# Group norm, 2-D DCT and residual: transfers of one group instead of pairs, partition sums later, mean taken off ahead of the residual

### What does this kernel compute?

```python
def reference(x):                      # x: (16, 256, 128, 128) float32
    def _gn(v, G=32, eps=1e-5):        # group norm, 8 channels a group
        B_, C_, H_, W_ = v.shape
        g = v.reshape(B_, G, C_ // G, H_, W_)
        m = jnp.mean(g, axis=(2, 3, 4), keepdims=True)
        s = jnp.var(g, axis=(2, 3, 4), keepdims=True)
        return ((g - m) / jnp.sqrt(s + eps)).reshape(v.shape)
    def _L0_conv_ref(x):               # 2-D DCT of each 128x128 image
        y = jnp.einsum('bchw,vw->bchv', x, dct_filter(128))
        return jnp.einsum('bchv,kh->bckv', y, dct_filter(128))
    return x + _L0_conv_ref(_gn(x))
```

### What does the change do?

Every load and store moves one group (512 KB), with a semaphore for each of the 32 slots; group g + 28 is loaded right behind the store of group g. The mean's share is taken off x's corner values group by group, after GpSimd's low part of the same group and ahead of the residual; the store waits for the residual alone. The last group's residual and store are made in two halves of four images each. The chain of a batch starts 7 groups ahead instead of 5, statistics run 15 groups ahead instead of 13, and TensorE's two sums stand 3 and 5 groups behind the chain's start instead of 2 and 3; one more batch at the start has its chain in the quick form.

```diff
@@ -33,7 +33,6 @@
 BANK = 512
 EPS = 1e-5
 
-PAIR = 2
 BATCH = 8
 RING = 32
 LOAD_AHEAD = 28
@@ -42,24 +41,23 @@
 SPLIT_RING = 3
 STAGE2_LAG = 2
 RESIDUAL_LAG = 2
-MEAN_LAG = RESIDUAL_LAG + 2
 T_GAIN = 64.0
 D_GAIN = 64.0
 
 
 FIRST_BATCHES = (BATCH // 2, BATCH // 2)
-FIRST_CHAINS = (-4, 0, 5)
+FIRST_CHAINS = (-4, 0, 5, 11)
 QUICK_PLACES = {(0, 2): [0], (1, 0): [1, 2, 3, 4], (1, 2): [5, 6, 7, 8], (2, 0): [9], (2, 1): [10, 11, 12, 13, 14]}
-CHAIN_PLACES = {(0, 2): [0], (1, 1): [1, 2], (1, 2): [3, 4], (2, 1): [5, 6, 7, 8], (3, 1): [9], (3, 2): [10, 11, 12],
-                (4, 0): [13, 14]}
+CHAIN_PLACES = {(0, 2): [0], (2, 1): [1, 2], (2, 2): [3, 4], (4, 1): [5, 6, 7, 8], (5, 2): [9], (6, 0): [10, 11, 12],
+                (6, 2): [13, 14]}
 FIRST_STATS = {-4: (0, 4), -3: (4, 5), -2: (5, 6), -1: (6, 6), 0: (6, 8), 1: (8, 9), 2: (9, 11), 3: (11, 13), 4: (13, 15),
-               5: (15, 17), 6: (17, 18), 7: (18, 20), 8: (20, 22), 9: (22, 23), 10: (23, 24)}
-TOTAL_PLACES = (2, 3)
-ROOT_PLACE = 4
-FIRST_ROOTS = (0, 3, 8)
-CHAIN_AHEAD = 5
+               5: (15, 17), 6: (17, 18), 7: (18, 20), 8: (20, 22), 9: (22, 23), 10: (23, 24), 11: (24, 25), 12: (25, 27),
+               13: (27, 28), 14: (28, 30), 15: (30, 31), 16: (31, 32)}
+TOTAL_PLACES = (3, 5)
+ROOT_PLACE = 6
+FIRST_ROOTS = (0, 3, 8, 14)
+CHAIN_AHEAD = 7
 STATS_AHEAD = CHAIN_AHEAD + BATCH
-SINGLE_LOADS = 4
 CHAIN = 15
 RATES = 4
 
@@ -87,8 +85,8 @@
     assert sum(sizes) == groups
     starts = [sum(sizes[:m]) for m in range(len(sizes))]
     batch_of = [m for m in range(len(sizes)) for _ in range(sizes[m])]
-    pairs_in = x.rearrange("b (q c) h w -> (b q) h c w", c=PAIR * IMAGES)
-    pairs_out = out.rearrange("b (q c) h w -> (b q) h c w", c=PAIR * IMAGES)
+    groups_in = x.rearrange("b (q c) h w -> (b q) h c w", c=IMAGES)
+    groups_out = out.rearrange("b (q c) h w -> (b q) h c w", c=IMAGES)
     dc_of_ones = float(dct_rows(P)[0].astype(np.float64).sum() ** 2)
 
     with ExitStack() as ctx:
@@ -128,9 +126,8 @@
         total_of_means, total_of_spreads, half_var, slack, rstd, var, dev_ps = chain_banks(
             psum("chain_ps", [P, BANK]), parts)
 
-        loaded = [sem(f"loaded{i}") for i in range(RING // PAIR)]
-        stored = [sem(f"stored{i}") for i in range(RING // PAIR)]
-        first_loaded = [sem(f"first_loaded{i}") for i in range(SINGLE_LOADS)]
+        loaded = [sem(f"loaded{i}") for i in range(RING)]
+        stored = [sem(f"stored{i}") for i in range(RING)]
         dct_loaded = sem("dct_loaded")
         bn_done = sem("bn_done")
         chain_done = sem("chain_done")
@@ -145,7 +142,9 @@
         tl_done = sem("tl_done")
         y_done = sem("y_done")
         added = sem("added")
-        out_done = sem("out_done")
+        mean_off = sem("mean_off")
+        y_first_half = sem("y_first_half")
+        last_half = sem("last_half")
 
         block = ctx.enter_context(nc.Block())
 
@@ -159,10 +158,7 @@
             return g // RING
 
         def arrival(g):
-            if g < SINGLE_LOADS:
-                return first_loaded[g], 16
-            s = slot(g)
-            return loaded[s // PAIR], (turn(g) + (1 if s >= SINGLE_LOADS else 0)) * 16
+            return loaded[slot(g)], (turn(g) + 1) * 16
 
         def place_in_batch(g):
             m = batch_of[g]
@@ -176,44 +172,36 @@
         @block.sync
         def _(sp):
             def load(g):
-                s = slot(g) // PAIR
+                s = slot(g)
                 if inside(g - RING):
                     sp.wait_ge(stored[s], turn(g) * 16)
                 sp.dma_start(
-                    x_ring[:, s * PAIR:(s + 1) * PAIR, :].rearrange("p g (i w) -> p (g i) w", w=P),
-                    pairs_in[g // PAIR],
+                    x_ring[:, s, :].rearrange("p (i w) -> p i w", w=P),
+                    groups_in[g],
                 ).then_inc(loaded[s], 16)
 
-            def store(g):
-                s = slot(g) // PAIR
-                sp.wait_ge(out_done, g // PAIR + 1)
+            def store(g, first=0, images=IMAGES):
+                s = slot(g)
+                if first + images < IMAGES:
+                    sp.wait_ge(last_half, 1)
+                else:
+                    sp.wait_ge(added, g + 1)
                 sp.dma_start(
-                    pairs_out[g // PAIR],
-                    x_ring[:, s * PAIR:(s + 1) * PAIR, :].rearrange("p g (i w) -> p (g i) w", w=P),
+                    groups_out[g][:, first:first + images, :],
+                    x_ring[:, s, first * P:(first + images) * P].rearrange("p (i w) -> p i w", w=P),
                 ).then_inc(stored[s], 16)
 
-            def step(g):
-                if g % PAIR == PAIR - 1:
-                    if inside(g):
-                        store(g)
-                    ahead = g + LOAD_AHEAD + 1 - PAIR
-                    if inside(ahead):
-                        load(ahead)
-
-            def load_one(g):
-                first = g % PAIR * IMAGES
-                sp.dma_start(
-                    x_ring[:, slot(g), :].rearrange("p (i w) -> p i w", w=P),
-                    pairs_in[g // PAIR][:, first:first + IMAGES, :],
-                ).then_inc(first_loaded[g], 16)
-
             sp.dma_start(dct[:, :], dct_t).then_inc(dct_loaded, 16)
-            for g in range(SINGLE_LOADS):
-                load_one(g)
-            for g in range(SINGLE_LOADS - LOAD_AHEAD, groups + RESIDUAL_LAG):
-                step(g)
-            for s in range(RING // PAIR):
-                sp.wait_ge(stored[s], groups // RING * 16)
+            for g in range(LOAD_AHEAD):
+                load(g)
+            for g in range(groups - 1):
+                store(g)
+                if inside(g + LOAD_AHEAD):
+                    load(g + LOAD_AHEAD)
+            store(groups - 1, 0, IMAGES // 2)
+            store(groups - 1, IMAGES // 2, IMAGES // 2)
+            for s in range(RING):
+                sp.wait_ge(stored[s], (groups // RING + (1 if s == RING - 1 else 0)) * 16)
 
         @block.vector
         def _(dve):
@@ -282,19 +270,28 @@
                                                           in1=root[:, 1, 0:n], op0=ALU.mult, op1=ALU.mult)
                 elif step == 14:
                     if batch >= RATES:
-                        dve.wait_ge(out_done, starts[batch - RATES + 1] // PAIR)
+                        dve.wait_ge(mean_off, starts[batch - RATES + 1])
                     last = nc.vector.scalar_tensor_tensor(out=dc_shift[:, b, 0:n], in0=rstd[:, 0:n], scalar=-dc_of_ones * T_GAIN,
                                                           in1=mean[:, 0:n], op0=ALU.mult, op1=ALU.mult)
                 last.then_inc(chain_done, 1)
 
             def residual(g):
-                s, (m, b, i) = slot(g), place_in_batch(g)
+                m, _, i = place_in_batch(g)
                 if i == 0:
                     dve.wait_ge(chain_done, (m + 1) * CHAIN)
+                dve.wait_ge(mean_off, g + 1)
+                if g == groups - 1:
+                    dve.wait_ge(y_first_half, 1)
+                    residual_part(g, slice(0, BANK)).then_inc(last_half, 1)
                 dve.wait_ge(y_done, g + 1)
-                nc.vector.scalar_tensor_tensor(out=x_ring[:, s, :], in0=y_ps[g % 2][:, :],
-                                               scalar=undo[:, b, i:i + 1],
-                                               in1=x_ring[:, s, :], op0=ALU.mult, op1=ALU.add).then_inc(added, 1)
+                cols = slice(BANK, COLS) if g == groups - 1 else slice(0, COLS)
+                residual_part(g, cols).then_inc(added, 1)
+
+            def residual_part(g, cols):
+                s, (_, b, i) = slot(g), place_in_batch(g)
+                return nc.vector.scalar_tensor_tensor(out=x_ring[:, s, cols], in0=y_ps[g % 2][:, cols],
+                                                      scalar=undo[:, b, i:i + 1],
+                                                      in1=x_ring[:, s, cols], op0=ALU.mult, op1=ALU.add)
 
             def chain_at(g, place):
                 for m in range(len(FIRST_CHAINS)):
@@ -371,20 +368,17 @@
                                         ALU.subtract).then_inc(tl_done, 1)
 
             def take_mean_off(g):
-                s, (m, b, i) = slot(g) - 1, place_in_batch(g - 1)
-                corner = x_ring[0:1, s:s + PAIR, 0:COLS:P]
-                shift = dc_shift[0:1, b, i:i + PAIR]
+                s, (m, b, i) = slot(g), place_in_batch(g)
+                corner = x_ring[0:1, s, 0:COLS:P]
+                shift = dc_shift[0:1, b, i:i + 1]
                 pool.wait_ge(chain_done, (m + 1) * CHAIN)
-                pool.wait_ge(added, g + 1)
                 pool.sem_inc(waits_passed)
-                nc.gpsimd.tensor_tensor(corner, corner, shift.unsqueeze(2).broadcast_to([1, PAIR, IMAGES]),
-                                        ALU.add).then_inc(out_done, 1)
-
-            for g in range(groups + MEAN_LAG):
-                if inside(g):
-                    low_of_t(g)
```

(18 more changed lines are left out.)

### Where does the old version spend its time?

The page is one execution under the profiler, slowest core; times in us unless marked ns, Lnnn a source line. Parts: engine busy times, 40 slices in busy tenths (PEclk is TensorE's granted clock), DMA queues, the critical chain, the costliest instruction groups (busy, mean ns, idle before and its releaser), DMA issues.

```text
span 1705.1 us, 50432 instructions
## 1 busy us (share of the span) xinstructions
PE 1671.4 (98%) x20740; PEld 1660.2 (97%) x20740; DVE 1406.0 (82%) x2513; ACT 1245.3 (73%) x2114; POOL 1139.0 (67%) x773
## 2 busy tenths in 40 slices
PE   6999999999999999999999999999999999999996
PEld 6999999999999999999999999999999999999996
DVE  7888888888888888888888888888888888888873
ACT  4677777777777777777777777777777777777774
POOL 3666666666666666666666666666666666666665
PEclk8999999999999999999999999999999999999998
DMA  9999999999999999999999999999999999999997
GB/s 276 315 322 317 327 315 324 314 323 327 323 318 321 319 308 327 324 330 323 322 319 327 315 326 319 315 321 322 317 324 321 321 323 319 323 320 321 314 309 221
DMA packets 667028, 540.20 MB, mean 317 GB/s; under 512 B 8240, under 2 KB 536752, under 8 KB 666800
## 3 DMA queue, kind: packets, MB, share of 16 engines
q1 hardware_dynamic: 666800, 536.97, 105.7%
HBM read 268.50 MB, written 268.44 MB: 315 GB/s over the span
## 4 chain that ended last, share of the span: by engine, by line
PE 87%; DMA 5%; DVE 3%; SPq 1%; ACT 1%; POOL 1%; issue 1%; POOLq 0%; ACTq 0%; DVEq 0%
PE t_ps L399 50%; PE y_ps L415 12%; PE y_ps L413 12%; PE y_ps L416 12%; DMA x_ring<-x_dram 5%; DVE part_stats L227 2%; PE chain_ps L422 2%; SPq L190 1%; POOL tl L370 1%; DVE x_ring L295 1%; ACT t_sb L344 1%; ACT th L344 1%; SPq L205 0%; POOL x_ring L380 0%; SPq L182 0%
## 5 line engine op out<-in xcount | busy, mean ns | idle before, releaser
L370 POOL TENSOR_TENSOR tl<-t_sb,th 128x1024 f16<-128x1024 f32 x512 | 1094.3, 2137 | 553.0 <-ACT t_sb L344 488.1
L399 PE MATMUL t_ps<-dct,x_ring 128*128 128x128 f32 x8192 | 1035.0, 280 | 7.9 <-DMA x_ring<-x_dram 6.1
L344 ACT ACTIVATE th<-t_ps,inverse 128x512 f16<-128x512 f32 x1024 | 703.9, 687 | 421.6 <-PE t_ps L399 420.9
L399 PEld LDWEIGHTS t_ps<-dct,x_ring 128*128 128x128 f32 x8192 | 960.9, 193 | 8.2 <-issue 6.0
L295 DVE SCALAR_TENSOR_TENSOR x_ring<-y_ps,undo,x_ring 128x1024 f32<-128x1024 f32 x512 | 656.4, 1282 | 232.4 <-PE y_ps L416 231.7
L413 PE MATMUL y_ps<-dh,th 128*128 128x128 f16 x4096 | 712.7, 219 | 1.4 <-DVE x_ring L295 1.4
L416 PE MATMUL y_ps<-dh,tl 128*128 128x128 f16 x4096 | 712.8, 219 | 0.0
L415 PE MATMUL y_ps<-dl,th 128*128 128x128 f16 x4096 | 712.8, 219 | 0.0
L344 ACT ACTIVATE t_sb<-t_ps,inverse 128x512 f32<-128x512 f32 x1024 | 705.0, 689 | 0.0
L227 DVE BATCH_NORM_STATS2 part_stats<-x_ring 128x6 f32<-128x512 f32 x1024 | 649.9, 677 | 29.4 <-DMA x_ring<-x_dram 29.2
L415 PEld LDWEIGHTS y_ps<-dl,th 128*128 128x128 f16 x4096 | 400.9, 98 | 5.9
(11 more groups left out here) (20 smaller groups left out, 136.6 us busy)
## 6 DMA issues: line engine op xcount, KB each, us to landing
out_dram<-x_ring SPq DMA_DIRECT2D x256, 1024.0 KB, 9.5
x_ring<-x_dram SPq DMA_DIRECT2D x254, 0.5 KB, 9.7
x_ring<-x_dram SPq DMA_DIRECT2D x4, 512.0 KB, 6.7
dct<-dct_dram SPq DMA_DIRECT2D x1, 64.0 KB, 1.8
```

The source lines that it names most:

```text
L344: last = nc.scalar.activation(into, t, ACT.Identity, scale=inverse[:, b, 1, i:i + 1])
L370: nc.gpsimd.tensor_tensor(tl[:, g % SPLIT_RING, :], t_sb[:, g % T_RING, :], th[:, g % SPLIT_RING, :], ALU.subtract).then_inc(tl_done, 1)
L399: last = nc.tensor.matmul(t_ps[n % T_BANKS][:, i % (BANK // P) * P:(i % (BANK // P) + 1) * P], x_ring[:, s, i * P:(i + 1) * P], dct[:, :], ...
```

### How fast was the old version?

| what | value |
| --- | --- |
| time, median of 3 runs | 1708.86 us (1701.40 to 1708.95) |
| the profiled execution's own time | 1706.9 us |
| its span | 1705.1 us |
| busy: PE, DVE, ACT, POOL | 98%, 82%, 73%, 67% of the span |
| PE idle before the chain's sums of means, waiting for VectorE | 11.4 us |
| SyncE's queue waiting for the mean to be off (L380) | 186.3 us in 135 waits |
| stores, issue to landing | 256 of 1024 KB, median 9.5 us |
| DMA | 540.20 MB, mean 317 GB/s |
| packets of loads and stores | 666800 in their queue; in all queues 536752 under 2 KB, 666800 under 8 KB |
| the mean taken off a pair (L380) | 256 times, mean 217 ns |
| granted TensorE clock, mean | 0.993 |

### What was expected?

TensorE was taken to set the pace, with DMA keeping up; gains of 0.7 us at the start, 6.5 at the end and 3.5 in the middle, about 11 us, gave 1698 us, range 1688 to 1709.

### Did it help?

Slower: a run takes 2.1% more time than it did.

The changed kernel takes 1737.73 us (median of 4, 1735.89 to 1746.74) against 1705.13 us (1699.26 to 1708.95) before: ratio 1.0211, 95% interval 1.0187 to 1.0234. It is slower by about 33 us, where 11 us less than the 1708.9 us measured until then had been forecast. The profiled execution took 1735.89 us, with a span of 1734.0 us.

What follows compares the result with a forecast made beforehand.

Steps and rivals of the forecast that it cites:

- the start: First loads: group 4 alone lands near 13.2 us, where the pair was waited for until 15.01; about 0.7 us gained.
- the middle: Gaps after 800 us: stores without two steps of lag, loads following, later totals; 3 to 4 of some 5 us idle back.
- the end: After the last matmul: shorter residual, mean already off, less store issue and data; 6 to 7 us gained.
- TensorE sets the pace: Whole span: TensorE busy throughout 400 to 800 us, DMA carrying about what it asks; nearly all is matmul work left alone.
- The way to the slower side: Whole kernel: twice the transfers, perhaps smaller load packets, lower 321 to 315 GB/s, giving about 1720 us; slower given 0.10.
- The evidence against it: At the start, single loads of groups 2 and 3 came 1.8 us apart, the next pair 3.65 us later: same rate.
- the term of 2.0 us: Part of the end: three quarters of 2.68 us, taken as issue of the last 1 MiB store, saved by quarter size.

### Why was the prediction wrong?

The forecast was 1698 us, 11 us less than the 1708.9 us measured before it; measured were 1737.7 us against 1705.1. The step that failed is the cost of the smaller load transfers: the sum of the start, the middle and the end held no term for it, on the ground that TensorE alone sets the pace and that the first single loads had arrived at the rate of a pair. With only the 1 MiB loads put back the changed kernel took 1693.9 us, so that term measured some 44 us.

**The main cause.** Loads went from 1 MiB to 512 KB, and DMA, which the kernel needs at full rate all the time, carries less that way: 314 instead of 322 GB/s between 400 and 800 us. The bytes are the same, so a lower rate and a longer time are one fact; which is the cause is told by changing the loads alone. With nothing but the 1 MiB loads put back into the changed kernel it took 1693.9 us, 6 us less than the kernel before on the same chip (1700.0); with nothing but the loads halved, the kernel before took 1754.2 us. The first removes the whole loss, the second makes one larger than it.

**"TensorE sets the pace" was half the truth.** TensorE was busy all of 400 to 800 us, and DMA carried what it asked for; I took the second for a consequence of the first. The two were level. A load was issued 21 us before its group's statistics at group 60 and 10 us before them at group 400, so DMA was already losing ground, and a DMA slower by 2 to 3% had little to draw on: after the change the lead was down to 6 us, the time of a landing, by group 100, where it had been 20. Half of this difference comes from statistics taken two groups earlier and did no harm: with the 1 MiB loads put back the lead was as short as a landing too, and TensorE was busy for 399.0 of the 400 us between 400 and 800. The other half is loads issued later, by a queue that DMA held back. Between 60 and 1600 us the rate went from 321 to 314 GB/s, 2.2% less, and the kernel took 2.1% longer. The busy share of the DMA engines (time of all packets over that of 16 engines) gave no sign of this limit: it was 1.07 in the kernel before, 1.07 in the slower changed one, and 1.11 at an unchanged time when every load of 1 MiB went in pieces of 512 bytes. The melting lead was the sign.

**The way to the slower side was seen and put aside.** It was named as twice as many transfers with smaller packets, lowering the rate to 315 GB/s, for about 1720 us. The rate was right (314 and 318 in two stretches); the time was 18 us too low. Some 10 of these come from dividing 537 MB, the loads and stores, by a rate that counts all of the 540.3 MB moved: at 315 GB/s these take 1715 us and not 1705. The rest is a mean rate below 315 (314 between 60 and 1600 us, 311 between 800 and 1200). Its mechanism was wrong in one half: with 512-byte reads in 1 MiB transfers the kernel took 1699.3 us against 1700.0, so small packets are free. With only the stores halved it took 1705.0 us, 4 to 5 us more. It is the size of the load transfers, and not that their packets are slower: one of 512 bytes takes 27.8 ns in the changed kernel and 28.1 with 1 MiB loads in such pieces.

**The evidence against it did not bear on the case.** Single loads arriving 1.8 us apart, at the rate of a pair, came from the first microseconds, when nothing was stored and TensorE did almost nothing. In a kernel of transfers alone, single loads and stores in turn even beat pairs, 344 against 334 GB/s; beside TensorE's matmuls they fell to 314, and pairs to 321. So small transfers in turn are not slow by themselves; their advantage goes when TensorE works. That they then carry less than pairs is not settled by this: beside all four engines it was 318 against 320, a difference within the scatter of that run, where the full kernels carried 314 and 322. Two halved loads one behind the other do carry less in every setting: 320 against 334 alone, 308 against 320 beside all engines, 307 against 322 in the kernel. The Trainium skill, page "DMA: Bandwidth & Descriptors", section "Bandwidth", advises transfers of at least 1 MiB, by measurements of loads issued from GpSimd. The full kernel agrees for loads; single loads and stores in turn with nothing else running do not, and there the measurement decides.

**The end** came out as forecast in its sum: 6 to 7 us, and the time from the last matmul to the end of the span went from 11.6 to 4.6 us, 7.0 less. Part of that is luck. The forecast put 13 us there, having taken the last residual but one for the last, and read a standstill of GpSimd of 2.68 us as the issue of the last store. That issue really took 2.85 us, almost the same, and 0.44 after the change, so the term of 2.0 us was 2.4.

**The start** came out near the forecast as far as it shows. The fifth group's statistics start 2.99 us after the fourth's instead of 3.65, which is 0.66 us for the 0.7 forecast. Their start at 13.55 us instead of 15.01 holds another 0.8 us by which all statistics start earlier, and such a shift is seen between runs of one schedule too (the first ones start at 5.06 to 5.95 us).

**The middle** was to give 3 to 4 us. With 1 MiB loads put back, TensorE was idle for 1.0 us between 400 and 800 and for 1.3 us between 1200 and 1600 us; before, 0 and 3.7, and in another run of the same schedule as before, 0 and 2.1. Little of the 3 to 4 us appears, and all of the change except the size of its loads brought 6 us, not 11. The end alone is worth 7.0 of them (4.6 us after the last matmul there too, against 11.6), so what start and middle gave was given back. The halved stores, which cost the kernel before 4 to 5 us, may be what took it; in the changed schedule they were not tested alone.

**What stays open.** Why halving loads costs DMA more than halving stores, with transfers alone (334 to 320 against 334 to 330 GB/s) as in the kernel (54 against 4 us), why single loads and stores in turn, the fastest form with nothing else running, carry 2.5% less than 1 MiB ones in the full kernel, and by what path TensorE's work takes DMA's rate.

### What carries over to other kernels?

Where an engine is busy all the time and DMA is too, look at the lead of the loads early and late in the same run: if it melts, DMA is a second bound, and a change of transfer size is a change of the bottleneck. A lead that is short but steady says nothing yet, as the kernel with 1 MiB loads put back shows. Judge a transfer size in the steady state, with TensorE at work, and treat loads, stores and the last store apart: here 1 MiB loads with small stores and a small last store beat both kernels (1693.9 us against 1700.0 for the kernel before). Do not read a wait's named releaser or its length as its cause before checking whether the queue is behind.

### What did the runs show of the hardware that was not expected?

- Reads of 512 bytes in a 1 MiB transfer carry as much as reads of 2048 bytes: 334 GB/s each with transfers alone, 322 each in the kernel. Where all packets are of 512 bytes, one takes 27.8 ns with loads of 512 KB and 28.1 with loads of 1 MiB.
- TensorE's matmuls take 26 GB/s from single transfers in turn (340 to 314) and 13 from 1 MiB pairs (334 to 321), though they touch no tile of the transfers. For VectorE, ScalarE and GpSimd together the loss read (340 to 334) is within the scatter of 30 us pieces. Beside all four engines both forms carry nearly the same (318 and 320).
- With nothing else running, larger was not better throughout: loads of 2 MiB with stores of 1 MiB carried 320 GB/s, loads and stores of 1 MiB in turn 334, of 512 KB in turn 344. Equal sizes in turn were the fastest forms, in one run.
- Loads of 64 partitions by 16 images carried 272 GB/s, against 320 for loads of 128 partitions by 8 images of the same 512 KB; a packet of 512 bytes took 34.8 ns on average in that stage and 27.8 in the other.
